# A fused attention and ternary feed-forward layer on eight cores: the order of the first stage

## The chip, the cores and the metric

The kernel runs on one Trainium2 chip with 8 cores. Every core runs the same program on its own share of the tokens; the cores don't exchange data. The metric is device time in microseconds (us) of the slowest core, as the median of several executions. Beside the timed runs stands one profiled execution, from which all rows of the trace in this text come; they are those of its slowest core, core 4. The engines are PE (matmul; PEld is its weight load, which overlaps), DVE (vector), ACT (scalar activation), POOL (general purpose, which here mostly issues DMAs) and SP (which only issues DMAs). "SPq" and "POOLq" are the queues of DMAs that SP and POOL issue.

## The reference

One layer with two residual blocks: `x` is [4, 4096, 1024] in f32, 16 heads of 64, hidden width 4096.

```python
# block 1: attention, keys and values from every third position
xn = layernorm(x)
k_tmp = concat([xn[:, :1], conv1d(xn, Wconv, stride=3)])        # 1366 rows
q, k, v = xn @ Wq.T, k_tmp @ Wk.T, k_tmp @ Wv.T
p = softmax(q k^T / 8 + mask)       # key j is masked where 3 j > query position
x = x + layernorm((p v) @ Wo.T + bo)
# block 2: ternary feed-forward
xn = layernorm(x)
h = silu(xn @ w1.T * s1) * (xn @ w2.T * s2)      # 1024 -> 4096, gated
h = gelu(h @ h1.T * s3);  h = gelu(h @ h2.T * s4)     # 4096 -> 4096, twice
x = x + layernorm(h @ w3.T * s5)                 # 4096 -> 1024
```

## The kernel before, in words

Two cores share one sequence. Each core computes keys and values for the whole of it (33 tiles of 128 tokens, `x_kv`, NT = 33) and queries for its own 2048 tokens, which it takes in two chunks of 1024. The program of each engine is written out by hand, and each engine works in its own order and waits on semaphores.

**First stage** (list `FIRST = EARLY + LATE`, made by `_first_order`, lines 97 to 138). All engines walk through this one list, each doing its part of an item. The items are: ("t", i), the transposition of normalised tile i on PE; ("q", c, s, ot), ("k", c, ot), ("v", kt, half), eight matmuls each of a projection for token chunk c; ("c", c, ot, w), one of three pieces of eight matmuls of the convolution, and ("cp", 0, 0 or 1), that of chunk 0, half each; ("x", i) and ("n", i), the statistics and the normalisation of tile i on DVE; ("kvq", n), POOL's loads of one head pair's keys, values and queries; ("s", i), an attention step of the first chunk of queries: PE computes the scores of step i and the product with the values of step i - 4 (LAGA), DVE takes the row maximum of i and normalises i - 1, ACT does the exponentials, SP transposes the probabilities of i - 1 by DMA. Steps 0 to 31 have 1 to 3 tiles of keys, 32 to 63 have 4 to 6 (the "f = 0" and "f = 1" steps); in the second kind the scores of a step share their PSUM (`ps_c`) with those of the step before (line 1055). ("wo", r) is the output projection of tile r of the first chunk (`project`, line 1084), its bias, its layernorm, the residual and the next layernorm.

The results of q, k and v leave PSUM by ACT into one of six small buffers (`ev`), and POOL stores them to DRAM; an eviction waits until the store of six items before has landed (line 944).

`_spread` lays the attention steps evenly between other items by their cost. In the list before, conv of chunk 1 (half), k and v of chunk 0 stand ahead of the first step; 64 steps are spread over the rest of the work down to v of chunk 2; then q of chunk 3, its conv, k and v, and eight output projections follow after the last step.

The weights arrive as f32 through two `stage` buffers on SP's queue (`load_weights`, line 356) in pieces of 1 MB, and DVE casts each into its bf16 place (`cast`, line 607). Tiles and weights share SP's queue in the order `FIRST_LOADS`, with three buffers `lx` for the tiles.

**Second stage**: for each chunk of 1024 tokens, 64 gated pieces (`gate`, `gate_silu`; a piece is 16 matmuls of 512 columns, eight for w1 and eight for w2), 128 half units for h1 and h2, then w3. Weights come through `stage` and a cast into a `ring` of three units. While the first chunk is in it, the attention of the second chunk runs beside (`beside`, line 1236), and its output projection from half unit 136 (WO_AT) on. PE executes

```python
for w12 in range(2):                                   # lines 1268-1272
    for kd in range(8):
        ins = t.matmul(pf[2 * (s % 2) + w12][:, :], cut(wt, w12 * 8 + kd, 128),
                       x2T[ch][:, kd * 1024 + th * 512:kd * 1024 + th * 512 + 512], ...)
```

for each gated piece s; `x2T` is the transposed, normalised input, made tile by tile by the output projection. Half `th` = 0 needs tiles 0 to 3, `th` = 1 all eight; `_sub` says which comes when (four pieces of each half in turn at the start).

Of the kernel before, what the change touches and what calls it, by code (L numbers as in the profile page):

```python
# [6 lines left out]
F32 = mybir.dt.float32  # L7
# [72 lines left out]
LAGA = 4  # L80
NA = 24
# [15 lines left out]
def _first_order():  # L97


    t = lambda a, b: [("t", i) for i in range(a, b)]  # L100
    q = lambda c: [("q", c, s, ot) for s in range(2) for ot in range(8)]
    early = t(0, 9) + q(0) + t(9, 18) + q(1) + [("cp", 0, 0), ("cp", 0, 1)]
# [3 lines left out]
    ln = lambda i: [(0.0, ("x", i)), (0.0, ("n", i))]  # L106
    only = lambda items: [it for _, *rest in items for it in rest]
    s = lambda a, b: [("s", i) for i in range(a, b)]
    late = only(conv(1, 0, 4) + k(0) + v(0)) + [("kvq", 0), ("kvq", 1), ("kvq", 2)]
    x1 = conv(1, 4, 6) + ln(18) + conv(1, 6, 7) + ln(19) + conv(1, 7, 8) + ln(20)  # L110
    kv = k(1) + v(1)
    for i in range(18, 27):
        x1 += [kv[i - 18], (0.6, ("t", i), ("x", i + 3), ("n", i + 3))]
    x2 = kv[9:] + [(1.0, g) for g in q(2)] + conv(2, 0, 2)
    late += _spread(x1 + x2, s(0, 32))
    x3 = conv(2, 2, 8) + k(2) + v(2)
    for n, i in enumerate(range(27, NT)):
        x3.insert(4 * n + 4 + n, (0.6, ("t", i), *([("x", i + 3), ("n", i + 3)] if i + 3 < NT else [])))
    late += _spread(x3, s(32, 64))
    last = only([(0.0, g) for g in q(3)])  # L120
    late += last[:4] + s(64, 65) + last[4:8] + s(65, 66) + last[8:12] + s(66, 67) + last[12:] + s(67, 68) + [("ld",)]
    c3 = only(conv(3, 0, 8))
    k3, v3 = only(k(3)), only(v(3))
    late += c3[0:6] + [("cast", 24), ("cast", 25)] + c3[6:12] + [("cast", 26), ("cast", 27)] + c3[12:18]
    late += [("wo", 0)] + c3[18:24] + [("wo", 1)] + k3[0:3] + [("wo", 2)] + k3[3:6] + [("wo", 3)] + k3[6:8] + v3[:1]
    late += [("wo", 4)] + v3[1:2] + [("wo", 5)] + v3[2:3] + [("wo", 6)] + v3[3:] + [("wo", 7)]
    late += [("cast", 28), ("cast", 29), ("wo", 8), ("cast", 30), ("cast", 31), ("wo", 9)]
# [8 lines left out]

EARLY, LATE = _first_order()
FIRST = EARLY + LATE

FIRST_LOADS = [(s[0], int(s[1:])) for s in  # L140
               ("x0 x1 w0 x2 w1 x3 x4 w2 x5 x6 w3 x7 x8 x9 x10 x11 w4 x12 w5 x13 w6 x14 w7 x15 w8 x16 w9 x17 "
                "w10 w11 w12 w13 w14 w15 w16 w17 w18 w19 w20 w21 w22 w23").split()]

NF = 176
B0 = 2
MASK_PE = 30
LAG = 2
WO_AT = 136
# [1235 lines left out]
```

## Time and profile before

| | us |
|---|---|
| median of 3 runs (3228.18 to 3229.56) | 3229.04 |
| the profiled execution | 3231.77 |
| span of its slowest core, core 4 (others from 3211.0) | 3230.1 |
| PE busy in that span | 3013.4 (93%) |
| DVE busy, ACT busy | 1135.9 (35%), 1103.4 (34%) |
| mean granted clock of PE, core 4 | 0.973 |

The profiled execution takes 2.7 us more than the median, and 1.7 us of it lie outside the slowest core's span. PE has nine tenths or more in the slices of the second stage; the first stage fills the first seven of the 40 slices of 81 us.

### The profile page before, as it was taken

The numbers are of one execution on the slowest core, as the hardware profiler recorded it, in microseconds if no ns is written. First come the engines' busy times: TensorE is split into PE (matmuls) and PEld (weight loads), VectorE is DVE, ScalarE is ACT, GpSimd is POOL, SyncE is SP. The second block draws the span as 40 slices with busy tenths as digits, with TensorE's granted clock in tenths as the row PEclk, the third lists the DMA queues.
The fourth block names the chain that finished last, engine by engine and source line by source line (L and its number), as shares of the span: only waits on it lengthen the run. The fifth ranks groups of instructions, "written<-read, shape, count | busy, mean of one in ns | idle before, by whom it ended". The sixth has DMA issues, their size and how long they took to land.

```text
span 3230.1 us, 42062 instructions; the slowest of 8 cores (3211.0 to 3230.1 us)
## 1 busy us (share of the span) xinstructions
PE 3013.4 (93%) x15404; PEld 1421.0 (44%) x15670; DVE 1135.9 (35%) x1708; ACT 1103.4 (34%) x1645; POOL 213.6 (7%) x259
## 2 busy tenths in 40 slices
PE   3788776899999999999999999999999999999997
PEld 2544343344444444444444444444444444444443
DVE  4335634455444444444433323432111111111123
ACT  3235534466555555555534410311101101101102
POOL 1123123000000000000001100200000000000002
PEclk9899888899999999999999999999999999999998
DMA  7746664666667675666676554744444433344452
GB/s 214 271 99 151 124 181 146 199 163 175 165 176 180 169 177 167 172 177 165 166 222 207 195 185 153 261 149 154 154 157 157 156 149 146 150 157 156 157 196 97
DMA packets 305529, 548.50 MB, mean 170 GB/s; under 512 B 231280, under 2 KB 232432, under 8 KB 256176
## 3 DMA queue, kind: packets, MB, share of 16 engines
q1 hardware_dynamic: 292368, 510.13, 51.7%
q0 software_dynamic: 12960, 35.67, 3.5%
q8 instruction: 129, 2.11, 0.3%
q14 instruction: 72, 0.59, 0.1%
HBM read 458.16 MB, written 33.03 MB: 152 GB/s over the span
## 4 chain that ended last, share of the span: by engine, by line
PE 87%; DMA 4%; DVE 3%; issue 3%; ACT 2%; POOL 0%; SPq 0%; DVEq 0%; ACTq 0%; POOLq 0%
PE pf L1291 55%; PE pf L1270 13%; PE pf L1314 6%; PE po_b L1230 2%; PE ps_b L1210 2%; DMA stage<-aw 2%; PE pf L1098 1%; PE pr L1142 1%; PE pg L1160 1%; PE pg L1133 1%; DVE att L688 1%; PE pr L1183 1%; ACT pc L878 1%; DMA ptc<-pc 1%; PE pr L1160 1%
## 5 line engine op out<-in xcount | busy, mean ns | idle before, releaser
L1291 PE MATMUL pf<-hsl,ring 128*128 128x512 bf16 x4001 | 888.6, 379 | 6.1 <-issue 1.6
L1291 PE MATMUL pf<-csl,ring 128*128 128x512 bf16 x4006 | 886.2, 379 | 5.4 <-issue 1.0
L633 DVE CAST ring<-stage 128x2048 bf16<-128x2048 f32 x352 | 424.3, 1225 | 938.7 <-PE pf L1291 788.7
L1291 PEld LDWEIGHTS pf<-csl,ring 128*128 128x128 bf16 x4096 | 397.8, 98 | 487.0 <-issue 12.3
L1291 PEld LDWEIGHTS pf<-hsl,ring 128*128 128x128 bf16 x4096 | 395.5, 98 | 490.4 <-issue 22.1
L1270 PE MATMUL pf<-x2T,ring 128*128 128x512 bf16 x2001 | 452.8, 384 | 29.4 <-DVE hsl L777 14.5
L1270 PEld LDWEIGHTS pf<-x2T,ring 128*128 128x128 bf16 x2048 | 201.5, 99 | 269.0 <-issue 40.0
L1004 ACT ACTIVATE hsl<-pf,scales 128x512 bf16<-128x512 f32 x128 | 88.0, 687 | 455.3 <-PE pf L1291 454.7
L1004 ACT ACT_TABLE_LOAD x116 | 148.8, 1283 | 249.9 <-PE pf L1291 249.6
L975 ACT ACT_TABLE_LOAD x128 | 164.2, 1283 | 174.8 <-DVE att L714 174.8
L1004 ACT ACTIVATE csl<-pf,scales 128x512 bf16<-128x512 f32 x128 | 88.0, 687 | 391.3 <-PE pf L1291 390.5
L1314 PE MATMUL pf<-ring,hsl 128*128 128x512 bf16 x1003 | 220.2, 379 | 1.1
L714 DVE TENSOR_REDUCE att<-ps_b 128x1 f32<-128x1024 f32 (+5 forms) x128 | 167.2, 1306 | 10.6 <-DVE ps_b L712 0.5
L777 DVE SCALAR_TENSOR_TENSOR hsl<-pf,scales,silu 128x512 bf16<-128x512 f32 x128 | 95.8, 750 | 188.4 <-ACT silu L994 188.3
L994 ACT ACTIVATE silu<-pf,scales 128x512 f32<-128x512 f32 x128 | 88.0, 687 | 212.9 <-PE pf L1270 203.3
L1314 PEld LDWEIGHTS pf<-ring,hsl 128*128 128x128 bf16 x1024 | 100.2, 98 | 120.8
L975 ACT ACTIVATE pb<-ps_b,att 128x1024 bf16<-128x1024 f32 (+5 forms) x128 | 151.2, 1181 | 1.5
L712 DVE TENSOR_TENSOR ps_b<-ps_b,maskb 128x128 f32<-128x128 f32 (+1 forms) x98 | 32.5, 332 | 278.1 <-PE ps_b L1210 278.1
L720 DVE RECIPROCAL att<-att 128x1 f32<-128x1 f32 x128 | 20.9, 164 | 213.7 <-ACT pb L975 213.7
L1142 PE MATMUL pr<-xT,wcv 128*128 128x384 bf16 (+1 forms) x576 | 91.7, 317 | 0.9 <-ACT ktmp L925 0.9
L593 POOL TENSOR_TENSOR ysb<-ysb,xrb 128x1024 f32<-128x1024 f32 x8 | 18.7, 2344 | 1113.3 <-ACT ysb L1009 1113.2
L1230 PEld LDWEIGHTS po_b<-ptb,vb 128*64 128x64 bf16 x1104 | 64.9, 109 | 54.2 <-issue 54.2
(125 smaller groups left out, 1833.7 us busy)
## 6 DMA issues: line engine op xcount, KB each, us to landing
stage<-fw SPq DMA_DIRECT2D x352, 1024.0 KB, 6.3
stage<-aw SPq DMA_DIRECT2D x32, 1024.0 KB, 7.3
lx<-x_kv SPq DMA_DIRECT2D x33, 512.0 KB, 5.4
xresa<-x_own SPq DMA_DIRECT2D x8, 512.0 KB, 5.1
xp_d<-xresa POOLq DMA_DIRECT2D x8, 512.0 KB, 3.5
xresb<-x_own SPq DMA_DIRECT2D x8, 512.0 KB, 6.9
xp_d<-xresb POOLq DMA_DIRECT2D x8, 512.0 KB, 3.6
xra<-xp_d SPq DMA_DIRECT2D x8, 512.0 KB, 8.0
```

Of the source, the lines that this page charges most:

```text
L633: v.tensor_copy(dst, stage[p % 2][:, :]).then_inc(s_cast, 1)
L714: v.tensor_reduce(att[:, i % 4:i % 4 + 1], ps_b[:, 0:w], AX.X, ALU.max, negate=True).then_inc(s_max, 1)
L777: v.scalar_tensor_tensor(hsl[:, m * 1024 + th * 512:m * 1024 + th * 512 + 512], pf[2 * (s % 2) + 1][:, :], scales[:, 32 + m:33 + m], silu[ ...
L975: a.activation(p_b[i % 2][:, 0:w], ps_b[:, 0:w], AF.Exp, bias=att[:, k:k + 1], scale=1.0, accum_out=att[:, 4 + k:5 + k]).then_inc(s_exp, 1)
L994: a.activation(silu[s % 2][:, :], pf[2 * (s % 2)][:, :], AF.Silu, bias=0.0, scale=scales[:, m:m + 1]).then_inc(s_silu, 1)
L1004: a.activation(dst[:, m * 1024 + th * 512:m * 1024 + th * 512 + 512], pf[2 * (m % 2) + th][:, :], AF.Gelu, bias=0.0, scale=scales[:, 64 + ...
L1142: ins = t.matmul(pgk[:, 0:NK[c]], cut(wcv[w], kd, D)[:, ot * 128:(ot + 1) * 128], cut(xT[c % 2], kd, 1152)[:, w * NK[c]:(w + 1) * NK[c]], ...
L1160: ins = t.matmul(pgk[:, 0:qn], cut(wq, kd, D)[:, ot * 128:(ot + 1) * 128], rhs, start=(kd == 0), stop=(kd == 7))
L1230: ins = t.matmul(po_b[hh * 64:hh * 64 + 64, (jj % 4) * 128:(jj % 4 + 1) * 128], vb[k][:, kt * 128 + hh * 64:kt * 128 + hh * 64 + 64], cut( ...
L1270: ins = t.matmul(pf[2 * (s % 2) + w12][:, :], cut(wt, w12 * 8 + kd, 128), x2T[ch][:, kd * 1024 + th * 512:kd * 1024 + th * 512 + 512], sta ...
L1291: ins = t.matmul(pf[2 * (m % 2) + th][:, :], cut(wt, k, 128), src[:, k * 1024 + th * 512:k * 1024 + th * 512 + 512], start=(k == 0), stop= ...
L1314: ins = t.matmul(pf[(tt + 4) % 8][:, :], hsl[:, k * 1024 + tt * 128:k * 1024 + tt * 128 + 128], cut(wt, kk, 512), start=(kq == 0 and kk == ...
```

## The change

- Weights of the first stage (wq, wcv, wk, wv; 24 pieces of 1 MB), of the output projection (4) and the first six pieces of the feed-forward (NR = 6) are no longer loaded to `stage` and cast by DVE. POOL issues DMAs that read f32 from DRAM and write bf16 to their place. In the list these are the items ("w", i), ("bo",) and ("ring", u).
- The tiles have SP's queue for themselves, tile 0 ahead of the constants, with six `lx` buffers for the first 18 tiles.
- Order: four pieces of wq and tiles 0 to 8; then q of chunk 0 with tiles 9 to 17 and the next eight weight pieces between its items; q of chunk 1 with the last twelve weight pieces, one after each item; then the convolution of chunk 0. Now k and v of chunk 0 come first in the late part, two outputs of conv 1 behind them, and then the attention steps: 0 to 31 over conv 1, k 1, v 1, conv 2; 32 to 61 over conv 3, q 3, q 2, k 2, v 2, k 3, v 3 and two output projections; 62, 63 and the last products beside two more; three after the last step; the eighth behind the first gated piece.
- In f = 1 steps the second head's scores no longer wait with the first's.
- The last four tiles of the output projection take the attention output from SBUF (`oTc`) and not through DRAM.
- The output projection adds the bias with one more matmul for each half (64 rows, bias split in two bf16 parts). The layernorm's division and the residual are one DVE operation for each half straight from PSUM (`wo_z`), the mean is left in (a constant of a row, which the next layernorm takes out) and subtracted at the very end (`zc`). ACT keeps the reciprocal root (`wo_rstd`) and the second norm; POOL adds nothing.
- `_sub` takes six pieces of each half in turn at the start.

```diff
-    early = t(0, 9) + q(0) + t(9, 18) + q(1) + [("cp", 0, 0), ("cp", 0, 1)]
+    early = [("w", i) for i in range(4)] + [("t", i) for i in range(9)]
+    t_at, w_at = {3: 1, 5: 1, 7: 1, 8: 1, 9: 1, 11: 1, 12: 1, 13: 1, 15: 1}, [6, 8, 10, 11, 12, 13, 14, 15]
+    for n, it in enumerate(q0):
+        early.append(it)
+        for _ in range(t_at.get(n, 0)):
+            early.append(("t", i))
...
+        if n in w_at:
+            early.append(("w", w))
...
+    for n, it in enumerate(q1):
+        early.append(it)
+        if w < NA:
+            early.append(("w", w))
...
+    late = only(k(0)) + [("x", 18), ("n", 18)] + only(v(0)) + [("x", 19), ("n", 19), ("x", 20), ("n", 20)]
+    late += [("kvq", 0), ("kvq", 1), ("kvq", 2)] + only(conv(1, 0, 2))
+    x1 = tiles(conv(1, 2, 8), 18, 27, 2) + k(1) + v(1) + tiles(conv(2, 0, 8), 27, NT, 3)
+    late += _spread(x1, s(0, 32))
+    x2 = conv(3, 0, 8) + [(0.0, ("bo",))] + qs(3) + qs(2) + k(2) + v(2) + [(0.0, ("ring", 0))]
+    kv = k(3) + v(3)
+    x2 += kv[:4] + [(3.5, ("wo", 0))] + kv[4:8] + [(3.5, ("wo", 1))] + kv[8:] + [(0.0, ("ring", 1))]
+    late += _spread(x2, s(32, 62)) + [("wo", 2)] + s(62, 64) + [("wo", 3)] + s(64, 68) + [("ring", 2)]
...
+    late += [("wo", 4), ("wo", 5), ("wn", 4), ("wo", 6), ("wn", 5)]
...
-    return (s % 4, s // 4) if s < 8 else divmod(s, 2)
+    return (s % 6, s // 6) if s < 12 else divmod(s, 2)
...
+                if it[0] == "w":
+                    i = it[1]
+                    g.dma_start(cut(first_w[i // 4], i % 4, 2048), aw[i]).then_inc(s_w[i], 16)
+                elif it[0] == "ring":
...
+                    for n in (2 * u, 2 * u + 1):
+                        g.dma_start(cut(ring[u], n % 2, 2048), fw[n]).then_inc(s_ring[n], 16)
+                elif it[0] == "bo":
+                    g.wait_ge(s_pg, conv_end[3])
+                    for i in range(4):
+                        g.dma_start(cut(woT[0], i, 2048), aw[NA + i]).then_inc(s_wol, 16)
...
+            def wo_sums(ch, r, ps):
+                v.wait_ge(s_wom, 8 * ch + r + 1)
+                sums([p[:, :] for p in ps], 32 * (r % 2)).then_inc(s_l1, 1)
+            def wo_z(ch, r, ps):
...
+                    ins = v.scalar_tensor_tensor(cut(z, half, 512), ps[half][:, :], rs, cut(z, half, 512),
+                                                 op0=ALU.mult, op1=ALU.add)
+                ins.then_inc(s_z, 1)
+                v.tensor_scalar(zc[:, G:G + 1], wst[:, c0 + 12:c0 + 13], rs, -1.0, op0=ALU.mult, op1=ALU.mult)
...
+                ordered(sums([cut(z, 0, 512), cut(z, 1, 512)], c0 + 16))
...
+                elif it[0] == "bo":
+                    v.wait_ge(s_bo, 16)
+                    ordered(v.tensor_copy(bo2[0][0:64, :], bo_f[0:64, :]))
...
+                    if ch == 0 and hs == 0:
+                        gate(0, 0)
+                        wo_z(0, 6, wo_ps(0, 6))
+                        wo_sums(0, 7, wo_ps(0, 7))
+                        gate(0, 1)
+                        wo_z(0, 7, wo_ps(0, 7))
...
-                    t.wait_ge(s_expa, 2 * (i - 1) if f == 0 else 2 * i)
+                    t.wait_ge(s_expa, 2 * (i - 1) if f == 0 else 2 * i - 1)
...
+                    ins = t.matmul(ps[half][:, :], sel[0:64, :], bo2[ch][0:64, half * 512:(half + 1) * 512],
+                                   start=False, stop=True)
...
+                                if ch == 0 and s == 1:
+                                    project(0, 7, wo_ps(0, 7))
+                                    t.wait_ge(s_z, 7)
```

## Rows read from the trace of the kernel before

**Rows 1.** Busy time by stretch: stretch, length, PE, PEld, DVE, ACT, POOL, PE clock, DMA.

```profile
0.00:44.30 44.30, 9.11 (x72) 6.98 (x72) 28.59 (x51) 14.18 (x28) 0.20 (x4) 1.00 0.79 236
102.70:189.70 87.00, 86.00 (x529) 52.66 (x531) 14.72 (x12) 19.15 (x42) 18.88 (x29) 0.97 0.56 189
197.80:316.00 118.20, 99.26 (x724) 53.54 (x726) 70.16 (x213) 67.26 (x211) 35.29 (x60) 0.93 0.60 148
316.00:438.00 122.00, 89.50 (x699) 41.85 (x700) 72.69 (x162) 66.70 (x158) 24.45 (x40) 0.86 0.65 123
438.00:562.60 124.60, 81.68 (x579) 52.55 (x582) 45.68 (x90) 44.32 (x103) 40.89 (x46) 0.83 0.57 170
583.10:3205.00 2621.90, 2602.85 (x12535) 1186.95 (x12789) 857.57 (x1108) 853.13 (x1025) 61.65 (x48) 1.00 0.54 169
```

**Rows 2.** What PE waited for, 0 to 600 us: total, times, longest, in us.

```profile
PE ptr L1122 <- DVE lb L655: 62.5, 17, 12.4
PE ps_c L1063 <- ACT pc L878: 33.0, 25, 3.9
PE pf L1098 <- DVE woa L633: 15.3, 1, 15.3
PE pf L1270 <- DVE ring L633: 12.1, 1, 12.1
```

**Rows 3.** Chain that ended last, to 200 us: start, length, what.

```profile
44.35 17.66 PE pg L1160 x120
...
120.81 31.21 PE pg L1133 x192
...
168.72 10.54 PE pr L1175 x64
179.31 10.32 PE pr L1183 x47
```

**Rows 4.** A stretch of loads (columns as in rows 1), and one line of issues.

```profile
80.00:100.00 20.00, 4.05 (x32) 3.10 (x32) 15.46 (x22) 6.55 (x13) 0.00 (x0) 0.50 0.97 336
...
y<-ysb POOLq DMA_DIRECT2D x8, 512.0 KB, 5.1
```

**Rows 5.** Timeline, one tile's layernorm on DVE: start, length, engine, line, operation.

```profile
7.70 0.69 DVE L645 BATCH_NORM_STATS2 lns<-lx 128x6 f32<-128x512 f32 x1 [2.21 <-DMA lx<-x_kv]
...
9.09 0.21 DVE L647 BATCH_NORM_AGGREGATE lns<-lns 128x2 f32<-128x12 f32 x1
...
11.44 0.81 DVE L655 TENSOR_SCALAR lb<-lx,lns 128x1024 bf16<-128x1024 f32 x1 [0.27 <-ACT lns L850]
```

**Rows 6.** Timeline of attention steps of both kinds on PE, and one exponential on ACT.

```profile
301.71 0.28 PE L1063 MATMUL ps_a<-ka,qa 64*128 64x256 bf16 x2
...
302.49 2.77 PE L1142 MATMUL pr<-xT,wcv 128*128 128x384 bf16 x16
...
395.56 0.39 PE L1063 MATMUL ps_c<-ka,qa 64*128 64x512 bf16 x2 [0.73 <-ACT pc L878]
...
396.45 1.49 PE L1175 MATMUL pr<-ktmp,wk 128*128 128x384 bf16 x8
...
398.72 0.45 PE L1063 MATMUL ps_c<-ka,qa 64*128 64x512 bf16 x4 [0.34 <-ACT pc L878]
...
403.27 0.80 ACT L878 ACTIVATE pc<-ps_c,att 128x640 bf16<-128x640 f32 x1 [3.39 <-DMA ptc<-pc]
```

**Rows 7.** Timeline of the output projection and the start of the gated pieces.

```profile
517.48 3.62 PE L1098 MATMUL pf<-woa,oa 128*128 128x512 bf16 x16
...
566.20 1.24 ACT L905 ACTIVATE x2a<-xresa,wst 128x1024 bf16<-128x1024 f32 x1
...
569.14 1.28 ACT L994 ACT_TABLE_LOAD   x1 [1.70 <-PE pf L1270]
...
582.25 1.41 DVE L777 SCALAR_TENSOR_TENSOR hsl<-pf,scales,silu 128x512 bf16<-128x512 f32 x2
...
583.14 16.71 PE L1270 MATMUL pf<-x2T,ring 128*128 128x512 bf16 x63 [10.68 <-DVE hsl L777]
```

More of the change, by code:

```diff
@@ L105, in _first_order @@
     v = lambda c: [(1.7, ("v", kt, half)) for kt in VT[c] for half in range(2)]
-    ln = lambda i: [(0.0, ("x", i)), (0.0, ("n", i))]
+    qs = lambda c: [(1.0, g) for g in q(c)]
     only = lambda items: [it for _, *rest in items for it in rest]
     s = lambda a, b: [("s", i) for i in range(a, b)]
[L109 to L127, printed above, removed]
+    def tiles(items, a, b, every):
+        out, i = [], a
+        for n, it in enumerate(items):
+            out.append(it)
+            if n % every == every - 1 and i < b:
+                ahead = [("x", i + 3), ("n", i + 3)] if i + 3 < NT else []
+                out.append((0.9, ("t", i), *ahead))
+                i += 1
+        assert i == b
+        return out
@@ L129, in _first_order @@
+    late += _spread(x2, s(32, 62)) + [("wo", 2)] + s(62, 64) + [("wo", 3)] + s(64, 68) + [("ring", 2)]
+    for r in range(4):
+        at, banks = late.index(("wo", r)), 0
+        for n in range(at + 1, len(late)):
+            banks += 2 if late[n][0] == "wo" else late[n][0] in "qkvtc"
+            if banks >= 2:
+                break
+        late.insert(min(n, late.index(("s", 65))) if r == 3 else n, ("wn", r))
+    late += [("wo", 4), ("wo", 5), ("wn", 4), ("wo", 6), ("wn", 5)]
     out = []
@@ L148 @@
 WO_AT = 136
-LOADS = [("a", n) for n in range(28)]
-for _n in range(2 * NF):
+LOADS = []
+for _n in range(NR, 2 * NF):
     LOADS.append(("f", _n))
@@ L478, in load_xr @@
                 sy.dma_start(xr[ch][i % n][:, :], xp_d[t * 128:(t + 1) * 128, :]).then_inc(s_xr[ch][i % n], 16)
-            for hp in range(2):
-                load_kvq(hp)
+            transpose_x2(5)
+            load_kvq(0)
+            for r in (6, 7):
+                transpose_x2(r)
+            load_kvq(1)
             for ch in range(2):
@@ L776, in gate @@
                 v.wait_ge(s_silu, S + 1)
+                if S == 16:
+                    for k in range(3):
+                        v.wait_ge(s_xps[0][k], 16 * count(k, 8, 3))
                 v.scalar_tensor_tensor(hsl[:, m * 1024 + th * 512:m * 1024 + th * 512 + 512],
@@ L1044, in tensor_program, with wait_w @@
             t.wait_ge(s_con, 1)
-            a_cast = lambda i: POS[("a", i)] + 1
+            def wait_w(kind):
+                for i in range(4 * kind, 4 * kind + 4):
+                    t.wait_ge(s_w[i], 16)
             def scores_a(i):
```

432 lines of the change are left out of this document (231 added, 201 removed).

## The prediction

> **What bounds the kernel now.** I first read the busy time by stretch, because a share of the whole span says nothing here: from 583.1 us to 3205 PE is busy 2602.9 of 2621.9 us at full clock, so that stage is matmul from end to end and no reordering of other engines can shorten it [rows 1]. What can be won lies before it. I therefore asked what PE waited for in the first 600 us, then followed the chain of waits, and last read the timeline at the places named there. In the first 44.3 us PE is busy for 9.1; its longest sum of waits in the stage, 62.5 us, is for normalised tiles [rows 1, 2]. These wait for loads: where the weights stream in, the DMA engines are at 0.97 of their time with 336 GB/s, and PE does 4 of 20 us [rows 4]. From 102.7 to 189.7 it is busy 86 of 87. In the attention it is busy 99 of 118 us (steps 0 to 31) and 89.5 of 122 (32 to 63), where 33.0 us go to exponentials that still hold the scores' PSUM. At the end 15.3 and 12.1 us go to weights that weren't loaded and cast [rows 1, 2].
>
> The gated pieces run twice: two before 572.5, the rest from 583.14, after a wait of 10.7 [rows 7]. At 3.45 us each (16 matmuls of 512; 3.62 with the fill of the pipeline [rows 7]), the stage is as long as if it had started at 583.1 - 6.9 = **576.2**. I work out where that point comes to lie; all after it stays.
>
> **Prices on PE.** 192 matmuls of 384 columns take 31.21 us, so eight take 1.30 [rows 3]; 48 of 512 (47 recorded) take 10.32, eight 1.72; other widths go by columns. An f = 0 step costs PE 302.49 - 301.71 = 0.78 with two key tiles, less with one; I take 0.70. A step with four tiles costs 396.45 - 395.56 = 0.89, with five or six more by columns; 1.03 on average [rows 6]. An output projection is 3.62 [rows 7], and two more matmuls of 512 for the bias make it about 3.9.
>
> **Start, to 155.** The bytes read stay the same: 18 tiles (9.4 MB), 24 weights (25.2 MB). Nothing is won by DMA volume, only by what comes first. Tiles 0 to 8, the constants and wq are 9.3 MB, 28 us at 336 GB/s [rows 4]. A layernorm takes DVE 1.6 + 0.8 = 2.4 us [rows 5], nine take 22, no longer held up by casts in its queue. As the two queues share, the ninth tile lands at about 32 and is in place at **38** (before: 44.3; bounds 33 and 44). q of chunk 0 is 15.7 us of matmuls, but tiles 9 to 17 pace it at 2.4 us: over at about 60.
>
> Then comes what the change adds without saying so. POOL's queue now carries 1 MB weights and the small stores of q in turn. I take it that one queue is served in the order of issue: then the store of an output lands only after the weights ahead of it, and an eviction waits for the store of six items before. The fourth output of conv 0 needs the PSUM of q output 13 of chunk 1, that the store of output 7, and ahead of that stands weight 18. Weight 4 is issued at about 48 (seven outputs of q at 1.3, and two tiles, after 38). Fifteen weights at 1.05 MB and 336 GB/s are 47 us; the tiles still to come and the stores take some 10 beside them: **105**. No row shows a casting DMA or a long load on this queue. Its lower end is 3.1 us for each MB, the loads of [rows 4]; the upper one, from the slowest POOL row, two stores of 512 KB one after the other, 5.1 each, is 10.2. I take 3.1, as it is the row of loads into SBUF. If stores aren't held, conv 0 waits only for its weights and this point comes 22 us earlier.
>
> The Trainium skill (DMA: Bandwidth & Descriptors, Queues, rings and completion order) says that each DMA engine consumes a ring's descriptors in order. By that rule the stores are held and the sum is as here; without it, it would be 3102. No row of before decides it.
>
> From 105, conv 0 needs 28 more (31.2 less three groups of eight already done), k and v 10.5 and 10.3 [rows 3], with an eviction between: k and v of chunk 0 end at **155** instead of 189.7. The two outputs of conv 1 (7.8) now cover the stores and head loads for which PE stood almost idle from 189.7 to 197.8: first step at **164**.
>
> **Steps 0 to 31.** Between them lie 42 conv groups (54.6), k 1 (10.4), v 1 (10.3), 15 tiles (6.8): 82.1, and 32 times 0.70: 104.5. Before, the same steps had about 64 + 22 = 86 us of work and took 118.2 [rows 1]. More work between steps fills such gaps, but nine tiles stand in the first third, one for each 3.9 us of PE; DVE has 2.4 for a tile and some 1.5 for the steps beside. I leave 13 us for this and for stretches at the lower clock (0.93 before): 118, to **282**. Bounds 108 and 130.
>
> **Steps 32 to 61.** conv 3 17.9, q 3 9.7, q 2 15.9, k and v of 2 and 3 34.7, two projections 7.7: 86, plus 30 times 1.03: 117, or 3.9 us a step. The chain from scores over maximum and exponential to the next scores is 398.72 - 395.56 = 3.16 us with four tiles [rows 6], about 4 with six; split scores take some of it away. So PE, not the chain, sets the pace, by little. What is late next: (a) at the end of conv 3 POOL issues 4 MB of wo, and the stores of q 3 queue behind: 12.5 us, longer beside the transpositions; the seventh output of q 3 comes two steps later, so ACT waits about 8 us in front of its exponentials, and transpositions land later (an exponential already waited 3.39 us for one [rows 6]): 11 together; (b) DVE waits in its own order for the bias to land, with the row maxima behind it: 3; (c) each projection holds two of three banks until sums, root and `wo_z` are done: 5 for two; (d) 2 for the clock. 138, to **420**; bounds 122 and 155.
>
> **Tail and gated start.** After step 61: projection 3.9, steps 62 and 63 to 8; the third projection's banks free when DVE has done step 63's maximum, step 62's normalisation and two halves of `wo_z` (1.41 as in [rows 7]), so the fourth runs from 12.5 to 16.3. DVE takes that projection's sums (1.6) ahead of step 63's normalisation: 18.7; transposition, 4.7 with issue; last product 24; three projections to **36.5**. Piece 0 and the eighth projection follow to 43.7. But piece 1 needs the seventh tile's `wo_z`, behind tile 5's norm, piece 0's silu and table loads (1.28 each [rows 7]): 49.5. Piece 4 needs the gate behind tile 7's `wo_z` and norm (1.24) and another table load: 68.6, not 62. Six pieces and a projection end at 75.5, 39 after 36.5, where 20.6 would be clean: the start counts as 36.5 + 18.4 = 55 after 420. **475**. Before, 124.6 us stood between 438 and the first piece. Bounds for this part 42 and 70.
>
> Costed at nothing: `wo_z`, sums and ACT's root for the second chunk, beside 2602.9 us of matmul with DVE 33% busy [rows 1]; uncovered they would be some 25 us. Casts from piece 6 on, as before. The second chunk's eight projections get two more matmuls each: **+3.4**, nothing hides these. The tail of the program has the same operations.
>
> **Sum** for the profiled execution: 3231.8 - (576.2 - 475) + 3.4 = 3134; it stands 2.7 above the median of the runs, so **3132**.
>
> **Rivals.** *POOL's stores aren't held by weights*: -22 at the start and -8 in (a): 3102. For it: nothing seen; against: one queue. 0.13. *The attention chain keeps the pace and new work adds to it*: ACT's evictions sit between exponentials, and before a step took 3.81 us with only 1.46 us of other work. With 2.87, added in full, 5.2 us a step: 30 of them and the 19 us of (a) to (c) are 175, not 138, +37; steps 0 to 31 get 0.57 each on top of the 118.2 of before, +18: 3187. For it: 33 us of waits on the exponentials [rows 2]; against: in them PE stood idle. 0.14. *Casting halves the rate*: 6.2 us a MB, +47 at the start, +8 at wo: 3187. 0.13. *Slower than before: the casting DMA as the new bound.* 19 pieces (15 and wo's four) lie on the path; the gain of 97 is gone at 3.1 + 97/19 = 8.2 us a MB. At 10.2, the far row, +135: 3267. 0.07. *The order doesn't do what it says at its end*: the tail is a chain of small operations and stays near 80 instead of 55: 3157. 0.03.
>
> **How the numbers follow.** Forecast 0.50, in 3112 to 3152 by its own bounds. The range takes in the first three rivals and the last, and leaves the casting bound out with some of the tails: **3095 to 3190**. Faster by over 0.2% (6.5 us, about what a measurement can tell): 0.91; within: 0.02; slower: 0.07.
>
> **What would show it.** First step near 164 with PE waiting in q of chunk 1 on evictions, those on stores; a weight landing each 3.1 us; steps 32 to 61 at 4.6 us with one long wait behind conv 3; 55 us from step 61 to the counted start; from there the same 2650. Wrong if a casting load takes 6 us or more of the queue, if the waits on `ps_c` don't shrink, or if the second stage grows by more than 3.4.

## The result: some 38 us faster where 97 were forecast

| | before | changed |
|---|---|---|
| profiled execution, us | 3231.77 | 3196.85 |
| other executions, us | 3228.18 to 3230.35 | 3187.02 |
| ratio, 95% interval | 1 | 0.988 [0.986, 0.991] |
| core 1: span, us | 3224.0 | 3176.0 |
| core 1: from the first instruction to the first attention step, us | 198.0 | 184.5 |

Two of the four executions of the changed kernel (3479.19 and 3492.09 us) ran with the cores of a die at a lower granted clock, so its median over all four, 3338.02 us, says nothing about the change, and spans and first steps below are compared without such executions, on cores whose granted clock over the span is 0.979 or more.

The kernel is faster, but by less than half of what I forecast. Its 3187 us lies at the upper edge of the range (3095 to 3190), where I had put rivals and not the forecast, and its 3197 beyond it.

I read core 1 of the changed kernel, because the slowest core, 6, had a lower granted clock in the first stage (last section). First the busy time by stretch, against [rows 1]. Columns: stretch, length, PE, PEld, DVE, ACT, POOL (busy us and instructions), clock of PE, busy share of the DMA engines, GB/s. (A packet's whole time is counted in the stretch in which it starts, so that the share can come out above 1.)

```profile
0.00:46.30 46.30, 9.15 (x73) 7.05 (x74) 24.49 (x50) 14.20 (x28) 2.50 (x8) 1.00 0.88 221
46.30:61.20 14.90, 13.79 (x90) 8.18 (x90) 6.98 (x13) 7.08 (x18) 3.75 (x7) 1.00 0.41 124
61.20:123.60 62.40, 37.94 (x266) 24.39 (x263) 13.83 (x25) 17.26 (x42) 23.74 (x43) 0.84 1.03 190
123.60:173.70 50.10, 48.55 (x282) 27.47 (x283) 0.00 (x0) 11.84 (x23) 9.44 (x16) 1.00 0.41 89
184.50:302.70 118.20, 109.53 (x825) 61.39 (x824) 66.29 (x202) 69.27 (x205) 23.95 (x39) 0.99 0.51 115
302.70:322.40 19.70, 19.70 (x211) 16.29 (x210) 10.90 (x25) 10.24 (x28) 4.79 (x9) 1.00 0.65 108
322.40:346.10 23.70, 3.01 (x37) 2.38 (x37) 3.51 (x6) 1.27 (x5) 2.58 (x5) 0.66 1.03 208
346.10:419.30 73.20, 71.46 (x634) 41.94 (x634) 38.67 (x88) 46.48 (x123) 34.98 (x63) 0.97 0.76 153
419.30:459.10 39.80, 31.12 (x187) 13.72 (x184) 22.57 (x51) 18.91 (x46) 8.16 (x14) 0.83 0.81 176
459.10:546.00 86.90, 62.09 (x281) 23.82 (x280) 38.67 (x83) 30.90 (x61) 6.24 (x11) 0.78 0.70 173
546.00:3176.00 2630.00, 2610.07 (x12765) 1181.59 (x12764) 871.38 (x1134) 853.52 (x1034) 61.22 (x48) 1.00 0.53 169
```

Read it from the bottom. From 546 us on PE is busy 2610 of 2630 us, so that almost nothing is left to win there, as before. The attention (184.5 to 419.3) is now PE at work almost without a gap, except from 322.4 to 346.1, where PE works 3 of 23.7 us. And from 61.2 to 123.6 PE works 38 of 62 us while the DMA engines have no time to spare (1.03). Those two stretches, with the late start of q at 46.3 and the projections after 419, hold the missing gain.

What PE waited for in the first 560 us, core 1 (total, times, longest, us), against [rows 2]:

```profile
PE ptr L1212 <- DVE lb L711: 38.9, 13, 19.9
PE ps_c L1126 <- ACT pc L942: 26.0, 8, 20.7
PE pg L1251 <- ACT ev L1002: 9.1, 5, 3.0
PE pg L1223 <- ACT ev L1002: 7.0, 4, 2.1
...
PE pr L1267 <- DVE xresa L792: 3.8, 1, 3.8
PE pr L1276 <- DVE xresa L792: 3.6, 1, 3.6
```

The 62.5 us for normalised tiles are 38.9. The 33.0 for exponentials (25 waits) are 26.0, but now one wait holds 20.7 of it. The 15.3 and 12.1 for weights of `woa` and `ring` are gone. New are the waits for evictions (`ev`) and for `wo_z` (L792).

The times by step, core 1:

| point | forecast | measured | off by | step's own error |
|---|---|---|---|---|
| q of chunk 0 starts | 38 | 46.3 | 8.3 | 8.3 |
| fourth group of conv 0 goes on freely | 105 | 123.6 | 18.6 | 10.3 |
| v of chunk 0 over | 155 | 173.7 | 18.7 | 0.1 |
| first step | 164 | 184.5 | 20.5 | 1.8 |
| step 32 | 282 | 302.7 | 20.7 | 0.2 |
| third projection (end of the spread steps) | 420 | 459.1 | 39.1 | 18.4 |
| second stage, counted start | 475 | 520.2 | 45.2 | 6.1 |
| span | 3132.3 | 3176.0 | 43.7 | -1.5 |

(The seventh gated piece began at 602.06 us on core 4 before and begins at 546.03 here, so the counted start is 576.2 - 56.0 = 520.2. The span of the forecast is 3134 less the 1.7 that lie around it.)

So two stages carry the error: the start, 20.5, and steps 32 to 61, 18.4. The rest of the distance to 3187 and 3197 is the spread of the cores: core 1 is the fastest of the eight.

### The profile page after: what moved, and what is told of

It is laid out like the page before. It is cut to its first block, busy times and chain, and to the rows that moved or that the text cites. A ratio compares the mean times of both kernels' runs of the same rounds, so it can differ in the third digit from the quotient of the medians.

```text
span 3195.3 us, 42076 instructions; the slowest of 8 cores (3176.0 to 3195.3 us)
## 1 busy us (share of the span) xinstructions
PE 3045.5 (95%) x15702; PEld 1422.0 (45%) x15702; DVE 1101.9 (34%) x1681; ACT 1083.2 (34%) x1617; POOL 187.6 (6%) x270
## 4 chain that ended last, share of the span: by engine, by line
PE 90%; DMA 3%; DVE 3%; issue 2%; ACT 1%; SPq 0%; DVEq 0%; POOLq 0%; ACTq 0%; POOL 0%
PE pf L1393 56%; PE pf L1372 13%; PE pf L1416 7%; PE po_b L1323 2%; PE ps_b L1303 2%; PE pr L1232 2%; DMA q_d<-ev 2%; PE pr L1267 1%; PE pf L1185 1%; PE pg L1223 1%; PE pr L1276 1%; DMA lx<-x_kv 1%; PE pr L1251 1%; PE pr L1185 1%; DVE att L738 0%
## 5 line engine op out<-in xcount | busy, mean ns | idle before, releaser
L1372 PEld LDWEIGHTS pf<-x2T,ring 128*128 128x128 bf16 x2048 | 200.1, 98 | 251.3 <-issue 19.8
L764 DVE TENSOR_REDUCE att<-ps_b 128x1 f32<-128x1024 f32 (+5 forms) x128 | 167.3, 1307 | 10.3 <-issue 0.2
```

The source lines that it names most:

```text
L764: v.tensor_reduce(att[:, i % 4:i % 4 + 1], ps_b[:, 0:w], AX.X, ALU.max, negate=True).then_inc(s_max, 1)
```

## Experiments on the start

My theory was the prediction's: evictions of q wait for stores, and stores stand in POOL's queue behind weights of 1 MB. This is how long a store of q took to land in the changed kernel, core 1 (all 32 stores of the first 150 us):

```profile
L608 POOL DMA_DIRECT2D q_d<-ev x32: 538/543/1031, 50.1 to 131.2; - x32
  ACT ev L1002: 45.7, 15
DMA to landing us min/median/max: 1.9/16.4/20.9
```

With nothing in the way a store takes 1.9 us, here 16.4 at the median, and evictions wait 45.7 us for them. That agrees with the theory, but doesn't prove that the queue is the cause.

**Stores in another queue.** SyncE (SP in the rows) issues the early stores of q, POOL keeps its place in the order and issues only weights:

```diff
-                    g.dma_start(q_d[it[3], :, q0:q0 + qn], ev[e % 6][:, 0:qn])...
+                    if it[1] >= 2: g.dma_start(...)          # POOL
+                elif it[0] == "q":                           # SyncE, between its load_x
+                    sy.wait_ge(s_pev, b + 1)
+                    sy.dma_start(q_d[it[3], :, q0:q0 + qn], ev[e % 6][:, 0:qn])...
```

> SyncE issues the 32 stores of q of chunks 0 and 1; POOL's queue carries the 24 weights alone, each still issued after the same output's eviction. Readings on core 1, against the changed kernel's profile (first matmul of k of chunk 0 at 152.6 us, first attention step at 184.5, span 3176.0). Theory (stores are held behind weights in POOL's queue): PE's waits for evictions in q of chunk 1 and conv 0 go, conv 0 waits for its own weights only; k of chunk 0 near 127, first step near 158, span near 3150. Rival (the weights' own landing paces conv 0, the DMA engines being full): k of chunk 0 not below 147, span not below 3170.

Measured, core 1: k of chunk 0 at 158.0 us, first step at 189.9, span 3185.7. Nothing was gained. The row of the stores:

```profile
L430 SPq DMA_DIRECT2D q_d<-ev x32: 319/320/908, 57.4 to 137.6; - x32
  ACT ev L1013: 46.5, 14
DMA to landing us min/median/max: 4.3/14.5/24.4
```

In a queue without a single weight a store still takes 14.5 us at the median, and evictions wait as long as before. So moving the stores doesn't free them. It doesn't follow that POOL's queue didn't hold them before, as a store can be held for one reason in one queue and for another in the other. The 32 stores aren't alike: three that are issued far apart, from 88 to 99.5 us with the engines at 0.96, land as in the first line, and eight issued from 103.4 to 126 us at 1.03 as in the second:

```profile
DMA to landing us min/median/max: 5.1/6.2/6.6
DMA to landing us min/median/max: 18.5/20.4/21.9
```

So full engines alone turn the 1.9 us into 5 to 7; the 20 come when stores follow one another. (In between, from 60 to 70 us, tile loads stand in the same queue.) From 105 to 135 us the engines took this from POOL's queue (q0) and SyncE's (q1; packets, MB, share of the 16 engines):

```profile
q0 software_dynamic: 1258, 4.57, 93.9%
q1 hardware_dynamic: 1340, 0.58, 9.7%
```

That is about one packet for one, whatever their size. A store is 128 packets of 384 or 768 bytes and a weight 128 of 4 KB (this run has 4096 of the small ones for 32 stores and 3072 of the large ones for 24 weights). So a store needs as many turns as a weight: 1340 packets in 30 us are 2.9 us for each 128, and six stores, one in each buffer, some 17, near the 18.5 to 21.9 above.

The prediction cited the Trainium skill (DMA: Bandwidth & Descriptors, Queues, rings and completion order) for the order within one ring; the next experiment bears on that. The same section says that a DMA engine takes turns between the queues that have work, packet by packet. The trace agrees, with 1340 of what the profile counts as packets from one queue to 1258 from the other.

**Evictions that wait for no store.** Each of the 32 outputs gets a buffer of its own, in memory that is free until the attention starts; the stores stay where they were:

```diff
-                    if e >= 6: a.wait_ge(s_st[e % 6], 16 * (e // 6))
-                    a.activation(ev[e % 6][:, 0:w], ...)
+                    if e >= 38: a.wait_ge(s_st[e % 6], 16 * (e // 6))
+                    a.activation(ev_of(e)[:, 0:w], ...)      # e < 32: own buffer
```

> Each of the 32 outputs of q of chunks 0 and 1 is evicted into a buffer of its own, so that no eviction waits for a store; the stores stay in POOL's queue. Core 1 of the changed kernel: k of chunk 0 at 152.6, last weight landed at 139.9, first step 184.5. Theory (what holds conv 0 is the eviction that waits for a store, and any store takes 12 to 20 us while weights stream, on whichever queue): PE's waits for evictions in q of chunk 1 and conv 0 go, k of chunk 0 near 130, first step near 164. Rival (the weights' own landing is the limit, the stores are only late beside it): k of chunk 0 above 145, first step above 178.

Measured on the mean of cores 2 to 7 (cores 0 and 1 had a lower granted clock): k of chunk 0 at 139.2 us, first step at 171.4, 15.6 earlier than in the changed kernel (187.0 on the mean of its cores 0 to 5, as in what follows); spans 3166.7, 16.2 less. The waits for evictions are gone. But k didn't reach 130, as on core 4 conv 0 now waits for its weights:

```profile
93.32 5.36 PE L1228 MATMUL pg<-xT,wcv 128*128 128x384 bf16 x32
102.08 7.04 PE L1228 MATMUL pg<-xT,wcv 128*128 128x384 bf16 x32 [3.40 <-DMA wcv<-aw]
115.26 23.29 PE L1228 MATMUL pg<-xT,wcv 128*128 128x384 bf16 x128 [6.14 <-DMA wcv<-aw]
140.03 10.70 PE L1272 MATMUL pr<-ktmp,wk 128*128 128x384 bf16 x64 [1.48 <-ACT ktmp L987]
```

So both are there, one behind the other: evictions that wait for stores, and the weights themselves.

This kernel also shows how POOL's queue is served, as nothing now limits how many stores stand in it. On core 4 the last weight, issued at 91.6 us, and the store issued right behind it took this long to land:

```profile
L591 POOL DMA_DIRECT2D wv<-aw x1: 652/652/652, 91.6 to 91.6; - x1
DMA to landing us min/median/max: 49.8/49.8/49.8
...
L612 POOL DMA_DIRECT2D q_d<-evw x1: 648/648/648, 92.2 to 92.2; - x1
DMA to landing us min/median/max: 49.5/49.5/49.5
```

The weight lands at 141.4 us and the store at 141.7: it waited for all that stood ahead of it. That agrees with the order within one ring that the prediction cited. The changed kernel has the same order, each store from 69 us on landing 0.1 to 0.6 us behind the weight ahead of it, but only six stores under way. So the prediction's cause is there: in POOL's queue a store lands only after the weights ahead of it. Another queue is no cure, because there its packets take turns with theirs.

**The price of a weight.** Weights 4 to 7 are each loaded once more, into memory that nothing reads:

```diff
                     g.dma_start(cut(first_w[i // 4], i % 4, 2048), aw[i]).then_inc(s_w[i], 16)
+                    if 4 <= i < 8:
+                        g.dma_start(dup[i - 4][:, :], aw[i]).then_inc(s_w[i], 16)
```

> Weights 4 to 7 are each loaded a second time, into free memory that nothing reads: four more casting loads of 1 MB on POOL's queue. Core 1 of the changed kernel: k of chunk 0 at 152.6, first step 184.5. Theory (each casting MB costs its 3.3 us on the path, as stores and weights stand in one queue): first step near 197 (+13), the same later all the way to the end. Rival (the loads are hidden behind layernorms and q): first step 184 to 188.

Measured: first step at 197.2 us on core 1 (+12.7), 198.9 on the mean of eight (+11.9); spans 3195.3 on the mean, 12.4 more. A casting load of 1 MB costs 3.0 to 3.2 us, and it is paid in full, to the end of the kernel. The 3.1 of [rows 4] was right.

**The first tiles.** POOL waits with its first weight until the third tile has landed:

```diff
                     i = it[1]
+                    if i == 0:
+                        g.wait_ge(s_lx[2], 16)
```

> POOL issues the first weight only when the third tile has landed. Core 1 of the changed kernel: first transposition 19.9, q of chunk 0 from 46.3, first step 184.5. Theory (wq's casting loads keep the first tiles from landing, and the layernorms after that go at 2.35 us each): first transposition near 12, q from 36 to 38, first step near 175. Rival (the bytes set it, whatever their order): q earlier by at most 3, first step 182 to 188.

Measured, core 1: first transposition at 14.0 us (19.9 before), q from 42.8 (46.3), first step at 183.6 (184.5). On the mean of the cores the first transposition comes 6.9 us earlier, q 4.6, the first step 5.0 (182.0), and the span is 5.7 less. That lies between the two: the tiles were held up by wq's casts, but 2.3 of what this wins is lost again before q starts. On core 1 alone only 0.9 is left at the first step.

**All three.** The run is start3: own buffers, the first weight after the third tile, and weights 4 to 19 issued with the 16 outputs of q of chunk 0. The last part aims at the second line of the first view: from 46.3 to 61.2 us the DMA engines were only 0.41 busy, because weight 4 isn't issued before the seventh output.

```diff
-    ..., w_at = ..., [6, 8, 10, 11, 12, 13, 14, 15]
+    ..., w_at = ..., list(range(16))
```

> Own buffers for the outputs of q, the first weight issued when the third tile has landed, and weights 4 to 19 issued with the 16 outputs of chunk 0's q instead of 4 to 11. Theory: three causes that add (stores, the first tiles, and 15 us from 46 to 61 in which the DMA engines are half idle because weight 4 isn't issued yet); q from 41, the last weight landed near 118 instead of 139.9, first step near 152. Rival (weights issued earlier hold back tiles 15 to 17, so the layernorms pace q and nothing comes of it): first step not below 164.

Measured: first step at 157.2 us on core 1, 157.9 on the mean (29.1 earlier), spans 3153.4 on the mean (29.5 less). That lies between the theory's 152 and the rival's 164; the last weight lands at 128.6 on the mean and not near 118. Two of the parts gave 15.6 and 5.0 by themselves; the third wasn't run alone, and makes up the other 8.5 if the gains add. On core 1 conv 0 runs from 92 us without a gap, where the changed kernel had this:

```profile
113.16 1.46 PE L1223 MATMUL pg<-xT,wcv 128*128 128x384 bf16 x8 [0.85 <-ACT ev L1002]
...
123.64 27.46 PE L1223 MATMUL pg<-xT,wcv 128*128 128x384 bf16 x168 [2.13 <-ACT ev L1002]
```

and start3 has this line:

```profile
92.24 31.63 PE L1230 MATMUL pg<-xT,wcv 128*128 128x384 bf16 x192
```

## Experiments on the end of conv 3

Here is the stop of 20.7 us on core 1: first two rows of SyncE's queue, then how long its 32 transpositions `ptc` took to issue (ns, least, median, most) and to land, then DVE, ACT and PE.

```profile
318.00 15.03 SPq L433 DMA_TRANSPOSE ptc<-pc  x2
333.13 0.51 SPq L475 DMA_DIRECT2D xresa<-bo_r  x1
```

```profile
L433 SPq DMA_TRANSPOSE ptc<-pc x32: 1217/1437/10788, 309.5 to 482.2; - x32
DMA to landing us min/median/max: 3.0/3.8/18.7
```

```profile
342.32 0.69 DVE L817 CAST bo2a<-xresa 64x1024 bf16<-64x1024 f32 x1 [20.20 <-DMA xresa<-bo_r]
345.19 0.69 ACT L942 ACTIVATE pc<-ps_c,att 128x512 bf16<-128x512 f32 x1 [22.29 <-DVE att L738]
346.12 1.36 PE L1126 MATMUL ps_c<-ka,qa 64*128 64x512 bf16 x4 [20.70 <-ACT pc L942]
```

At 322.3 us POOL issues wo's four casting loads. The transposition that SyncE issues at that moment takes 10.8 us to issue instead of 1.4. Behind it in SyncE's order stands the bias load, issued at 333.1, landed at 342.3. DVE waits for it in its own order, and the row maxima stand behind. So two holds stand one behind the other. From 325 to 335 us the engines took 488 packets from SyncE's queue and 387 from POOL's, again near one for one, where two transpositions by themselves took 1056 packets in 5 us (core 4 of the kernel without wo's load below, 315 to 320 us); that this is what holds the transposition was tested by no run. The measure for what follows is the time from the exponential of step 36 to that of step 55; it is 99.7 us on the mean of the eight cores of the changed kernel (320.7 to 420.1 on core 1).

**The bias split later.** DVE's two instructions on the bias move from the end of conv 3 to just before the first projection, as an item of their own:

```diff
-    x2 += kv[:4] + [(3.5, ("wo", 0))] + ...
+    x2 += kv[:2] + [(0.0, ("bs",))] + kv[2:4] + [(3.5, ("wo", 0))] + ...
```

> DVE splits the bias just ahead of the first projection instead of at the end of conv 3. Core 1 of the changed kernel: exponential of step 36 at 320.7, of step 37 at 345.2, 24.5 between, where a step takes 4. Theory (two causes one behind the other: the four loads of wo hold SyncE's transpositions of steps 35 and 36 for 15 us, and the bias load stands behind them; DVE waits for it with the row maxima behind): 13 to 16 between. Rival A (DVE's wait alone): 4 to 6. Rival B (the transpositions alone): 22 to 25.

Measured: step 37 comes 3.2 us after step 36, so the stop isn't there any more. But it comes two steps later, when an exponential waits for that transposition's landing (core 1):

```profile
ACT pc L942 <- DMA ptc<-pc: 22.4, 4, 15.1
...
PE ps_c L1126 <- ACT pc L942: 15.4, 3, 13.5
```

Steps 36 to 55 take 95.0 us on the mean: 4.7 of the 20 are won. My expectation of where the stop would lie was wrong. The 3.2 us are nearest to Rival A's number, but not by its cause: DVE's wait is gone and the stop goes on, now for the held transposition, which was Rival B.

**wo's loads spread.** One 1 MB load with every eighth output of q instead of four at once:

```diff
-    x2 = conv(3, 0, 8) + [(0.0, ("bo",))] + qs(3) + qs(2) + ...
+    x2 = conv(3, 0, 8) + [(0.0, ("bo",))]
+    for n, it in enumerate(qs(3) + qs(2)):
+        x2 += [it] + [(0.0, ("wl", n // 8))] * (n % 8 == 5)      # POOL loads piece n // 8
```

> The four casting loads of wo are issued with the 6th, 14th, 22nd and 30th output of q of chunks 3 and 2 instead of all at the end of conv 3; the bias is loaded and split where it was. Core 1 of the changed kernel: 24.5 us from the exponential of step 36 to that of step 37. Theory (the burst holds SyncE's queue): the bias lands 7 to 9 us after conv 3, 8 to 12 between. Rival (the wait of DVE for the bias is there whatever POOL loads): 20 to 25. A single load may hold a transposition by 3 us each; then steps 38 to 55 take 4 to 8 us more in all.

Measured on the mean of the cores: 12.3 us between steps 36 and 37, just above the theory's 8 to 12, but steps 37 to 55 take 84.8 instead of 75.4, more than the 4 to 8 that I had allowed; steps 36 to 55 in all 97.2. What leaves the one place comes back in small pieces.

**Both, and in pieces of 256 KB.** The second kernel has the bias late too, and 16 loads:

```diff
+        x2 += [it] + [(0.0, ("wl", n // 2))] * (n % 2)
...
+                    g.dma_start(cut(woT[0], it[1], 512), aw[NA + i][:, 512 * j:512 * j + 512])...
```

> The two edits together: bias split just ahead of the first projection, and wo's four 1 MB loads one to every eight outputs of q. From the exponential of step 36 to that of step 55 (core 1): 99.4 us in the changed kernel (19 steps at 4.0 would be 76), 95.0 with the bias late alone, 97 on the mean of the cores with the loads spread alone. Theory (two separate holds, each worth what it takes away by itself): the gains add, 91 to 93. Rival (one hides the other: a transposition held in the burst and DVE's wait overlap, and 1 MB at a time holds little): 80 to 85.

> Bias late, and wo in 16 loads of 256 KB, one after every second output of q. Exponential of step 36 to that of step 55, core 1: 99.4 in the changed kernel. Theory (a transposition waits for the casting load that is under way, 0.8 us for 256 KB and not 3.3, and three buffers of exponentials absorb that): 78 to 84, span 3156 to 3162. Rival (the MB cost the same in whatever pieces, as the engines' time is what the transpositions lack): 91 to 96, span above 3168.

Measured, steps 36 to 55: with both 94.9 us on the mean (90.9 on core 1, the others up to 99.9), with 16 small loads 99.5 (97.6 on core 1). On the mean the two gains don't add: the bias late alone had 95.0. My theory of a transposition that waits for the single load under way is refuted: smaller loads of the same 4 MB bring nothing, and were 4.6 us worse. With 256 KB pieces the engines' busy share on core 1 was 0.92 to 1.30 in each 10 us from 320 to 400, with both edits 0.81 to 1.19.

**wo not loaded at all.** GpSimd (POOL in the rows) clears wo's memory instead; then the same with the bias late.

```diff
-                        g.dma_start(cut(woT[0], i, 2048), aw[NA + i]).then_inc(s_wol, 16)
+                        g.memset(cut(woT[0], i, 2048), 0.0).then_inc(s_wol, 1)
```

> wo isn't loaded at all: GpSimd clears its memory instead, so the first chunk's output projections multiply by zero; everything else as in the changed kernel. From the exponential of step 36 to that of step 55: 99.9 us there on the mean of the cores, whichever way wo's 4 MB were cut or placed 95 to 100. Theory (the DMA engines are 0.65 to 0.85 busy in this stretch, and the 4 MB fill them): SyncE's transposition at conv 3's end issues in 1.4 us instead of 10.8, DVE waits 7 to 8 us for the bias, 83 to 87 in all. Rival (bias, o_d and x_own, 2 MB on SyncE's own queue, do it): 93 to 100.

> The same with the bias split just ahead of the first projection. wo isn't loaded, its projections multiply by zero. Theory: no wait is left at conv 3's end, steps 36 to 55 at PE's pace, 76 to 79. Rival (bias, o_d and x_own do it): 86 to 95.

Measured, steps 36 to 55: 87.5 us (cores 4 to 7; the others had a lower granted clock) and 84.5 us. In the first, the transposition at conv 3's end takes 1.9 us to issue, the longest of all 4.6, and DVE waits 6.9 us for the bias instead of 20.2 (core 4):

```profile
DVE bo2a L817 <- DMA xresa<-bo_r: 6.9, 1, 6.9
```

So wo's 4 MB account for 12.2 of the 99.7, which is 3.0 us a MB, near the price at the start; with the bias late in both kernels for 10.5 (95.0 to 84.5), 2.6 a MB. DVE's wait for the bias makes 3.0 more when wo is away. The last 84.5 are not down at the 76 to 79 of the theory. What the other 6 to 8 us are wasn't settled: the 2 MB of bias, `o_d` and `x_own` in SyncE's queue would cost about that at the same price, but GpSimd's 7.2 us of clearing, ahead of stores of q, are new in these kernels too.

## Experiments on the pace of the steps, and a faster version

**Less work between the steps.**

```diff
-                    for kd in range(8):
+                    last = 4 if c == 2 else 8
+                    for kd in range(last):                       # q of chunk 2: half of its products
```

> The projection q of chunk 2 does four of its eight products (it leaves out the other half of the sum): 7.8 us of PE work less among attention steps 38 to 50, nothing else changed. Core 1 of the changed kernel: step 37's exponential at 345.2, step 62's at 466.1, that is 120.9 between. Theory (between its stalls PE sets the pace): 113 to 115 between. Rival (the chain of scores, maximum, exponential keeps the pace and projections only fill its gaps): 119 to 121.

Measured: on core 1 120.6 us from step 37 to step 62, which is the rival's range; on the mean of eight 119.4 against 122.0; up to step 55, before the projections come, 72.1 against 75.4. Of 7.8 us of PE work taken away 3 come out. So both have a share: PE sets the pace by little, and 0.2 us a step below it something else takes over. On core 1 PE's waits for exponentials behind the stop rise from 1.2 to 3.3 us, which fits the chain of scores, maximum and exponential.

**The edits together**, with wo in 16 loads and then in four; and the changed kernel once more.

> start3's three edits and those of wo_fine in one kernel. Theory (the two places are far apart and their gains add, 29 us at the start and 16 at the end of conv 3): spans 3134 to 3142, ratio to before 0.971 to 0.976. Rival (wo_fine brings nothing): spans near 3150, ratio 0.977 to 0.980.

Ratio to before 0.979 [0.977, 0.981], fastest execution 3158.73 us, as start3 alone (3158.87): the gains of the start are real, wo_fine brings nothing.

> start3's three edits, the bias late, and wo in four loads one to every eight outputs of q. Theory (gains at the start 30, at conv 3's end 5): spans near 3148, ratio to before 0.974 to 0.978. Rival (the end of conv 3 gives nothing that can be measured): 0.978 to 0.981, as the kernel with wo in 16 loads.

Ratio 0.977 [0.976, 0.979], fastest execution 3153.63 us. Edits that only change who waits for whom take the changed kernel from 0.988 to 0.977, some 73 us less than before instead of 38. The 5 us of the bias and the spread loads are at the limit of what can be told.

> The changed kernel once more, beside best on the same chip, to have its ratio to the kernel before from more executions: 0.985 to 0.991 by both theories.

Ratio 0.988 [0.986, 0.990], 3186.83 and 3189.17 us: the first result stands.

## Why the prediction was wrong, step by step

**Direction: right; mechanism: right in the main.** Two terms of the sum were too small, the start by 20.5 us and steps 32 to 61 by 18.4, and they are most of what is missing. Faster was given 0.91. The waits named in "What would show it" are there: PE waits in q of chunk 1 for evictions, these for stores; one long wait behind conv 3; waits on `ps_c` shrink, from 33.0 to 26.0 us, of which the stop is 20.7. (In the sum itself 3134 less 2.7 is 3131 and not 3132.)

**Start: the term was mis-sized by 20.5.** Three parts make 18.6 of it; the rest is k, v and the conv outputs ahead of the first step.
- Start of q: 46.3 instead of 38. I priced the loads by bytes, with the ninth tile at 32, and didn't ask in which order they would land. The tiles share the engines with wq's four loads, so DVE waits for its second tile until 17.4 us and the first transposition comes at 19.9. Behind that the layernorms, at 2.35 us each when their tile is there (I had 2.4), can't catch up. In w_after, where the first tiles land ahead of the weights, q starts 4.6 us earlier on the mean; what the rest is wasn't tested.
- Weight 4: issued at 61.2 instead of 48, so 14.9 us after q's start instead of 10. It stands behind the seventh output of q in POOL's order. PE is busy for 13.8 of the 14.9: the first four outputs of q take 7.2 us where I had 5.2 (a matmul of q takes 0.53 us up to 50 us and 0.33 from there on). One tile is waited for, 1.1 us. The eviction and the store's issue ahead of the weight I had left out. In those 15 us the engines were 0.41 busy.
- From there to conv 0's fourth group: 62.4 instead of 57. The 3.1 us a MB held (w_twice); by subtraction the stores and tiles beside them cost 5 more.

The 22 us that I set against stores behind weights were too many by 6: 15.6 in ev_wide, which then ran into the weights. The reason was right, as the landings of ev_wide show. The rival "stores aren't held" at 3102 is refuted by them, and even in another queue the stores' packets had to take turns with those of the weights. "Casting halves the rate" (3187) has the right time for a wrong reason: w_twice gives 3.0 to 3.2 us a MB. Before and after, POOL's queue took this share of the engines:

```profile
q0 software_dynamic: 12960, 35.67, 3.5%
```

```profile
q0 software_dynamic: 17520, 52.58, 6.9%
```

6.9% of 3195.3 less 3.5% of 3230.1 is 107 us for 34 more loads of 1 MB: 3.2 each. The bound of 10.2 from a far row, and with it the case of a slower kernel, was never near.

**Steps 0 to 31: right, in part by luck.** 118.2 us, forecast 118; but PE was busy 109.5 us where I had 104.5, and idle for 8.7 where I had left 13 for gaps and clock.

**Steps 32 to 61: mis-sized by 18.4** (156.4 instead of 138). PE's busy time is 125.3 where I had 117. Away from stops the 1.03 a step of [rows 6] held: from 391.46 us on four steps in a row take 0.88, 1.00, 1.22 and 0.99. What I had priced at 2, in (d), is the clock behind the stops, granted 0.66 on the mean from 322.4 to 346.1 and 0.83 from 419.3 to 459.1. The products of k and v (L1267, L1276), many of them behind these stops, are busy 21.1 + 19.8 = 40.9 instead of 34.7. The other 10 us are waits. (a) and (b), priced at 14, cost 20.7 of pure standstill. In (a) I had looked for the wait at POOL's stores, and it was at the issue of SyncE's transposition; I had priced the bias at 3, as a load that starts when conv 3 ends; but it stood in SyncE's order behind the held transposition, and started 11 us later. (c), two projections that hold two of three banks, priced at 5, shows 7.4 of waits and slow matmuls behind each:

```profile
424.50 1.05 PE L1267 MATMUL pr<-ktmp,wk 128*128 128x256 bf16 x8
429.35 1.86 PE L1267 MATMUL pr<-ktmp,wk 128*128 128x256 bf16 x8 [3.80 <-DVE xresa L792]
```

Eight products of k take 1.05 us ahead of the wait and 1.86 behind it, with the granted clock at 0.50, the lower of its two levels, after 3.8 us of standstill. I priced the wait and left out what the clock takes afterwards.

**Tail: nearly right.** 61.1 from the third projection to the counted start instead of 55. The two waits that I had put ahead of pieces 1 and 4 are there:

```profile
503.95 3.63 PE L1372 MATMUL pf<-x2T,ring 128*128 128x512 bf16 x16
...
516.56 12.74 PE L1372 MATMUL pf<-x2T,ring 128*128 128x512 bf16 x48 [4.79 <-DVE xresa L792]
535.60 10.01 PE L1372 MATMUL pf<-x2T,ring 128*128 128x512 bf16 x32 [6.29 <-DVE hsl L832]
```

**Second stage: right.** From the seventh piece on 2630.0 us against 2628.0 before; the bias matmuls were to cost 3.4.

**The chain rival** (5.2 us a step, 3187) had the right time and the wrong place. Between the stops steps take 73.2 / 19 = 3.9 us with PE busy 71.5 of 73.2; half_q2 shows that the chain may be close below, not that it rules. (Its 1.46 us of other work isn't what [rows 1] give, 89.5 / 32 - 1.03 = 1.77; with that it would have been some 9 us faster.)

**The range.** The two large errors point the same way. The first tiles, the transposition at conv 3's end and the bias all stood beside large loads, and I had given each its price alone. I had left out of the forecast's own bounds that such errors add.

## What to carry to other kernels

When a stretch has the DMA engines at 1.0, a small transfer in it can take many times its price alone, in whatever queue it stands: a store of 48 KB took 16 us, a transposition's issue 11. Behind large loads in their own queue it waits for all of them; in another queue it takes turns with them packet for packet, so that its number of packets counts and not its bytes. So take the waits for small transfers off the path (buffers of their own, an operand that is fetched earlier or used later) and fill the stretches in which the engines idle. Here neither cutting the large transfer into pieces nor sending the small one by another queue gained anything. And of each load that is added, ask what stands ahead of it in the order of the engine that issues it: it starts when that is through, not when its own wait is over.

## What the runs showed of the hardware

**A casting load costs what a plain one costs.** 2.6 to 3.0 us a MB left out at wo, 3.0 to 3.2 added at the start, 3.2 by the page's share of the engines, against 3.1 for the plain loads of [rows 4].

**Two queues share the engines packet for packet.** With both full, 1340 packets of SyncE's queue (mostly of 384 bytes) and 1258 of POOL's (4 KB) were moved in the same 30 us of q_on_sp; in POOL's queue alone a store landed 0.3 us behind the weight ahead of it, after 49.5 us (ev_wide).

**SyncE's transposition can be held at issue.** Its issue took 1.4 us at the median and 10.8 when four casting loads were issued by POOL at the same moment; with none, at most 4.6.

**Two cores of a die at a clock of their own.** In the profiled execution cores 6 and 7 had 0.80 and 0.79 in the stretch from 84 to 240 us, with PE busier than on cores that had 0.99 (rows as in the first view, core 3 and core 6):

```profile
core 3: us, PE busy (x) PEld busy (x) DVE busy (x) ACT busy (x) POOL busy (x), PEclk, DMA share, GB/s
84.00:240.00 156.00, 124.13 (x821) 70.39 (x820) 39.95 (x108) 51.92 (x139) 36.40 (x63) 0.99 0.67 134
...
core 6: us, PE busy (x) PEld busy (x) DVE busy (x) ACT busy (x) POOL busy (x), PEclk, DMA share, GB/s
84.00:240.00 156.00, 133.34 (x733) 71.86 (x732) 30.69 (x78) 42.21 (x110) 31.89 (x55) 0.80 0.60 122
```

Core 6 reached its first step 14 us after core 3 and stayed that much behind. In ev_wide and no_wo it was cores 0 and 1, in bias_late 4 and 5, in most profiles none. What sets it off wasn't tried.
